# Attention probabilities: split in row layout and transposed by DMA, in place of TensorE transposes followed by a split

## The chip, the core and the metric

The kernel runs on one core of a Trainium2 chip. The metric is device time in microseconds (us), from the first to the last instruction with what lies around them, smaller is better. A core has a matrix engine (TensorE, PE in the profile), a vector engine (VectorE, DVE), an activation engine (ScalarE, ACT), a general engine (GpSimd, POOL), a queue engine that here only issues DMAs (SyncE, SP), and 16 DMA engines that all issued transfers share. Each engine runs its own instruction list in order, and the kernel writes every wait between engines by hand, as a semaphore and a count.

## The reference

A graph attention layer of eight heads, then a mixture of two of eight experts, over 2048 rows of 256 values:

```python
x = x + gnn(layernorm(x))            # q, k, v = x @ Wq, x @ Wk, x @ Wv, read as (8, 2048, 256)
    a = einsum('hnd,hmd->hnm', q, k) * 256 ** -0.5
    a = a + spatial_encoding + edge_encoding      # both are adj
    mask = spatial_encoding == 0.0
    a = where(mask, -1000000.0, a)
    a = softmax(a, axis=-1)
    a = where(mask, 0.0, a)
    out = einsum('hnm,hmd->hnd', a, v); out.transpose(1, 0, 2).reshape(n, 8 * d) @ Wout
x = x + ffn(layernorm(x))            # the gate picks 2 of 8 experts for all rows
```

Everything is float32. The kernel keeps precision by splitting each operand of a matmul into two float16 parts, a high part (the value rounded) and a low part (the rest), and adding the products high by high, high by low and low by high.

## The kernel before

A head has 16 tiles of 128 query rows (NT = 16). One tile with the work on it is called a unit: 128 units over the 8 heads. The head first projects its q, k and v (32 blocks of 12 matmuls) and folds `Wout` into v, which gives `vo`. Then each unit goes through these steps:

- **scores**, PE, lines 462 to 464: four groups g of six matmuls of 512 columns, one PSUM bank each (banks 0 to 3).
- **bias**, DVE, `bias_half`, L889: two instructions of 1024 columns add the masked adjacency row (`bias`, re-read from HBM for each unit after head 0, 1 MB) into `logits` in float32 and take the maximum. Each frees two score banks. L895 negates the maximum.
- **exponential**, ACT, L697, in place over 2048 columns of `logits`.
- **transposes**, PE, `transpose_probs`, L519: per group of 512 columns four 128 by 128 float32 transposes into a PSUM bank (4 or 5).
- **split**, ACT `copy_pT` L703 writes the high half `pT_hi` from that bank, then DVE `split_pT` L900 writes the low half `pT_lo`.
- **weigh**, PE, L530 and L532: per group four pairs of matmuls, `pT_hi` against high and low of `vo` together (512 columns) and `pT_lo` against the high part (256 columns).
- **out**: ACT L708 copies one half of the result, DVE L913 and L916 scale it and add it to `rows`.

The order on PE inside a head is written out by hand. A step is: scores of group g of unit i, the transposes of a group of unit i-2 or i-1, weigh of group g of unit i-2. The weighing of a unit so begins four steps after the last scores of that unit. In head 0 DVE L923 and POOL L399 make the bias from the adjacency matrix, and SP stores it to HBM; in later heads SP's queue loads it back.

## Time and profile before

| | |
|---|---|
| median of 3 runs | 2109.16 us (2107.65 to 2109.99) |
| profiled execution, first to last instruction | 2107.3 us |
| PE busy | 2077.0 us, 99% |
| DVE busy | 1195.5 us, 57% |
| ACT busy | 828.0 us, 39% |
| DMA queue share of 16 engines | 22.3% |
| granted TensorE clock, mean | 0.995 of 2.4 GHz |

The profiled execution's own time outside its span is not given apart; its span lies 1.9 us under the median of the runs. Busy time of an engine is the union of its instructions. Matmuls overlap in the engine, so the mean of one (379 ns for 512 columns) is longer than the distance from one to the next; distances are read from the timeline.

### The profile page before, as it was taken

How to read it: one execution, taken by the hardware profiler on the slowest of the kernel's cores; microseconds unless marked ns; L12 is line 12 of the kernel's file. 1: busy time of each engine (PE TensorE's matmuls, PEld its weight loads, DVE VectorE, ACT ScalarE, POOL GpSimd, SP SyncE). 2: the span in 40 equal slices, each digit the busy share in tenths (PEclk: the TensorE clock that was granted, in tenths of full speed). 3: DMA queues.
4: the chain of work that ended last, by engine and by line, in shares of the span. 5: the costliest groups of instructions: out<-in, count | busy, mean ns of one | idle time of the engine just before them, and what ended most of it. 6: DMA issues, size and time to landing. Idle time of an engine off the chain costs nothing.

```text
span 2107.3 us, 40612 instructions
## 1 busy us (share of the span) xinstructions
PE 2077.0 (99%) x13521; PEld 1363.9 (65%) x13521; DVE 1195.5 (57%) x2358; ACT 828.0 (39%) x1270; POOL 131.6 (6%) x80
## 2 busy tenths in 40 slices
PE   7999999999999999999999999999999999998999
PEld 6566676667666676667666676667666676665666
DVE  7766655555555555555555555555545556666644
ACT  5433444344433444344433343344334343334322
POOL 1444200000000000000000000000000000011200
PEclk9999999999999999999999999999999999999999
DMA  6644202221222202221222202221222102222000
GB/s 209 236 163 171 108 24 100 80 80 45 80 80 80 84 21 100 80 80 45 80 80 81 83 21 98 80 80 45 80 80 89 71 26 94 80 80 81 11 10 21
DMA packets 37278, 170.21 MB, mean 81 GB/s; under 512 B 3444, under 2 KB 15750, under 8 KB 18822
## 3 DMA queue, kind: packets, MB, share of 16 engines
q1 hardware_dynamic: 37254, 169.90, 22.3%
q8 instruction: 14, 0.23, 0.0%
q14 instruction: 10, 0.08, 0.0%
HBM read 151.01 MB, written 18.87 MB: 81 GB/s over the span
## 4 chain that ended last, share of the span: by engine, by line
PE 97%; DVE 2%; issue 1%; ACT 0%; POOL 0%; DVEq 0%; POOLq 0%; ACTq 0%
PE psum L530 21%; PE psum L462 18%; PE psum L464 18%; PE psum L463 18%; PE psum L532 11%; PE psum L519 11%; DVE w_parts L816 0%; DVE pT_lo L1079 0%; PE psum L471 0%; DVE wo_lo L816 0%; DVE pT_hi L1077 0%; DVE w_parts L822 0%; DVE bias L923 0%; DVE vo L878 0%; DVE vT_lo L878 0%
## 5 line engine op out<-in xcount | busy, mean ns | idle before, releaser
L530 PE MATMUL psum<-vo,pT_hi 128*128 128x512 f16 x2048 | 692.9, 379 | 0.2
L703 ACT ACTIVATE pT_hi<-psum 128x512 f16<-128x512 f32 x512 | 301.7, 594 | 784.3 <-PE psum L519 783.9
L532 PE MATMUL psum<-vo,pT_lo 128*128 128x256 f16 x2048 | 558.2, 273 | 0.0
L900 DVE TENSOR_TENSOR pT_lo<-psum,pT_hi 128x512 f16<-128x512 f32 x512 | 352.6, 690 | 356.4 <-ACT pT_hi L703 356.3
L462 PE MATMUL psum<-k_mem,q_mem 128*128 128x512 f16 x1024 | 388.5, 379 | 0.0
L463 PE MATMUL psum<-k_mem,q_mem 128*128 128x512 f16 x1024 | 388.3, 379 | 0.0
L464 PE MATMUL psum<-k_mem,q_mem 128*128 128x512 f16 x1024 | 388.3, 379 | 0.0
L530 PEld LDWEIGHTS psum<-vo,pT_hi 128*128 128x128 f16 x2048 | 200.4, 98 | 183.9 <-DVE pT_lo L900 1.6
L519 PEld LDWEIGHTS psum<-ident,logits 128*128 128x128 f32 x2048 | 253.5, 141 | 93.9 <-DVE pT_lo L900 1.9
L519 PE MATMUL psum<-ident,logits 128*128 128x128 f32 x2048 | 305.9, 273 | 0.0
L697 ACT ACTIVATE logits<-logits,negmax 128x2048 f32<-128x2048 f32 x128 | 255.4, 1995 | 63.5 <-DVE negmax L895 63.5
L889 DVE CUSTOM_DVE_ANT_0 logits<-psum,bias,max_a 128x1024 f32<-128x1024 f32 x128 | 164.2, 1283 | 173.6 <-PE psum L464 173.6
L532 PEld LDWEIGHTS psum<-vo,pT_lo 128*128 128x128 f16 x2048 | 200.4, 98 | 23.0
L462 PE MATMUL psum<-xT_hi,w_parts 128*128 128x256 f16 x768 | 211.3, 275 | 2.0 <-DVE xT_lo L872 2.0
L463 PE MATMUL psum<-xT_lo,w_parts 128*128 128x256 f16 x768 | 211.2, 275 | 0.0
L464 PE MATMUL psum<-xT_hi,w_parts 128*128 128x256 f16 x768 | 211.1, 275 | 0.0
L889 DVE CUSTOM_DVE_ANT_0 logits<-psum,bias 128x1024 f32<-128x1024 f32 x128 | 156.6, 1224 | 81.5 <-PE psum L464 76.0
L464 PEld LDWEIGHTS psum<-k_mem,q_mem 128*128 (+1 forms) x1024 | 100.2, 98 | 121.2 <-issue 0.5
L462 PEld LDWEIGHTS psum<-k_mem,q_mem 128*128 (+1 forms) x1024 | 100.3, 98 | 119.3 <-issue 0.3
L463 PEld LDWEIGHTS psum<-k_mem,q_mem 128*128 (+1 forms) x1024 | 100.3, 98 | 72.4 <-issue 0.3
L392 POOL TENSOR_TENSOR ln_r<-ln_v,minus_half 128x1 f32<-128x1 f32 (+1 forms) x24 | 14.4, 598 | 1635.8 <-DVE ln_v L835 1635.8
L399 POOL TENSOR_TENSOR bias<-bias,adj_raw 128x2048 f32<-128x2048 f32 x16 | 88.6, 5535 | 137.6 <-DVE bias L923 137.6
(116 smaller groups left out, 1940.3 us busy)
## 6 DMA issues: line engine op xcount, KB each, us to landing
bias<-bias_tiles SPq DMA_DIRECT2D x112, 1024.0 KB, 4.8
adj_raw<-in_adj SPq DMA_DIRECT2D x16, 1024.0 KB, 6.8
bias_tiles<-bias SPq DMA_DIRECT2D x16, 1024.0 KB, 4.8
x_raw<-in_x SPq DMA_DIRECT2D x8, 256.0 KB, 2.7
rows<-in_x SPq DMA_DIRECT2D x2, 1024.0 KB, 8.6
logits<-in_L_ffn_w SPq DMA_DIRECT2D x8, 256.0 KB, 3.7
bias<-in_L_ffn_w SPq DMA_DIRECT2D x8, 256.0 KB, 6.5
logits<-in_L_gnn_Wk SPq DMA_DIRECT2D x3, 512.0 KB, 13.4
```

Source lines behind the costliest of these rows:

```text
L392: nc.gpsimd.tensor_tensor(ln_r[:, cols], ln_v[:, cols], minus_half[:, cols], ALU.pow).then_inc(ln_steps, 1)
L399: nc.gpsimd.tensor_tensor(by_position(bias[:, k]), by_position(bias[:, k]), by_column(adj_raw[:, k]), ALU.add).then_inc(bias_made, 1)
L462: nc.tensor.matmul(o, a_hi, b_hi, start=first, stop=False)
L463: nc.tensor.matmul(o, a_hi, b_lo, start=False, stop=False)
L464: return nc.tensor.matmul(o, a_lo, b_hi, start=False, stop=last)
L519: mm = nc.tensor.transpose(pT_bank(g, last_tile)[:, b * P:(b + 1) * P], logits[:, par, g * BANK + b * P:g * BANK + (b + 1) * P], ident[:])
L530: nc.tensor.matmul(bank(OUT0 + par), pT_hi[:, g, sl], vo[:, t].rearrange("p a d -> p (a d)"), start=(t == 0), stop=False)
L532: mm = nc.tensor.matmul(bank(OUT0 + par)[:, D:2 * D], pT_lo[:, g, sl], vo[:, t, 0], start=False, stop=(t == NT - 1))
L697: nc.scalar.activation(logits[:, par], logits[:, par], ACT.Exp, bias=negmax[:, par:par + 1], scale=1.0, accum_out=rowsum[:, par:par + 1]). ...
L703: nc.scalar.activation(pT_hi[:, g], pT_bank(g, last_tile), ACT.Copy).then_inc(pT_hi_ready, 1)
L889: nc.vector.tensor_tensor_reduce(logits[:, par, cols], psum[:, 2 * half:2 * half + 2].rearrange("p b n -> p (b n)"), bias[:, par, cols], 2 ...
L900: nc.vector.tensor_tensor(pT_lo[:, g], pT_bank(g, last_tile), pT_hi[:, g], ALU.subtract).then_inc(pT_split, 1)
```

## The change

The PE transposes of the probabilities go, with their PSUM banks. After the exponential, ACT writes the high parts of the tile in row layout (`copy_p`, two instructions of 1024 columns from SBUF) into `p16[:, 0]`, and DVE the low parts (`split_p`, two of 1024) into `p16[:, 1]`. SP issues one crossbar transpose DMA for the 128 by 2048 float16 high parts and one for the low parts. The source `p16` exists once, so the next unit's copy waits for the transfer of this one's; the target `pT` exists twice.

On PE a unit is weighed ten steps after its first scores (LAG = 10), that is six steps after its last. The first two units of a head are scored ahead, with the v and `vo` projections of the head after them, and the k and q projections are interleaved with the last two weighings of the head before. The bias loads move from SP's queue to ACT's.

```diff
+PT_AHEAD = 8
+LAG = 10
+        p16 = sb("p16", [P, 2, N], F16)
+        pT = sb("pT", [P, 2, 2, NT, P], F16)
...
+            def transpose_tile(unit, par):
+                sp.wait_ge(p_hi_ready, 2 * unit + 2)
+                sp.wait_ge(pT_used, 4 * unit + 4)
+                own_wait(sp)
+                sp.dma_start_transpose(pT[:, par, 0], p16[:, 0]).then_inc(pT_hi_loaded[par], 16)
+                sp.wait_ge(p_split, 2 * unit + 2)
+                own_wait(sp)
+                sp.dma_start_transpose(pT[:, par, 1], p16[:, 1]).then_inc(pT_lo_loaded[par], 16)
...
-            def transpose_probs(g, par, group, last_tile=False):
-                if not last_tile:
-                    pe.wait_ge(pT_split, group + 1)
-                for b in range(4):
-                    mm = nc.tensor.transpose(pT_bank(g, last_tile)[:, b * P:(b + 1) * P],
-                                             logits[:, par, g * BANK + b * P:g * BANK + (b + 1) * P], ident[:])
-                mm.then_inc(pT_ready, 1)
...
+            def weigh(h, u0, k, first_of_four):
+                unit, g = u0 + k // 4, k % 4
+                par = k // 4 % 2
+                if first_of_four:
+                    pe.wait_ge(pT_hi_loaded[par], h * (8 * NT) + 8 * u0 + 16 * (k // 8) + 16)
+                    pe.wait_ge(pT_lo_loaded[par], h * (8 * NT) + 8 * u0 + 16 * (k // 8) + 16)
+                    pe.wait_ge(rows_added, h * NT + unit + 1)
...
+                with pe.Fori(1, NT // 2 - 1) as pair:
+                    for j in range(2, 10):
+                        step_scores(h, 2 * pair, j)
+                        step_weigh(h, 2 * pair, j - LAG)
...
+            def copy_p(h, v, par, q):
+                if h is not None:
+                    act.wait_ge(pT_hi_loaded[1 - par], h * (8 * NT) + 8 * v + 8 * par)
+                    act.wait_ge(p_split, 2 * (h * NT + v))
+                cols = slice(q * HALF, (q + 1) * HALF)
+                nc.scalar.activation(p16[:, 0, cols], logits[:, par, cols], ACT.Copy).then_inc(p_hi_ready, 1)
...
+            def slot(h, v, par, loads, stored=False):          # ACT
+                exp_row(1 - par, h * NT + v - 1)
+                if loads is not None:
+                    load_bias(loads, 1 - par, stored)
+                for q in range(2):
+                    probs(h, v - 1, 1 - par, q)
+                copy_out(1 - par, h * NT + v - 3)
...
+            def split_p(h, v, par, q):                         # DVE
+                dve.wait_ge(p_hi_ready, h * (2 * NT) + 2 * v + q + 1)
+                if not (isinstance(h, int) and isinstance(v, int) and h == v == 0):
+                    dve.wait_ge(pT_lo_loaded[1 - par], h * (8 * NT) + 8 * v + 8 * par)
+                    own_wait(dve)
+                cols = slice(q * HALF, (q + 1) * HALF)
+                nc.vector.tensor_tensor(p16[:, 1, cols], logits[:, par, cols], p16[:, 0, cols],
+                                        ALU.subtract).then_inc(p_split, 1)
...
+            def slot(h, v, par, first, last, masked):
+                if masked:
+                    mask(v + 1, 1 - par, True)
+                split_p(h, v - 1, 1 - par, 0)
+                if last and not (isinstance(v, int) and v == 3):
+                    second_norm(v - 4, par)
+                add_bias(h, v, par, 0, first)
+                split_p(h, v - 1, 1 - par, 1)
+                finish(h, v - 3, 1 - par, last)
+                row_scale(1 - par, h * NT + v - 1)
+                add_bias(h, v, par, 1, first)
```

How PE's list changes in the loop over the units of a head. First one step of before (scores, transposes, the first pair of weigh):

```order
L462 MATMUL psum<-k_mem,q_mem 128x512
L463 MATMUL psum<-k_mem,q_mem 128x512
L464 MATMUL psum<-k_mem,q_mem 128x512
L462 MATMUL psum<-k_mem,q_mem 128x512
L463 MATMUL psum<-k_mem,q_mem 128x512
L464 MATMUL psum<-k_mem,q_mem 128x512
L517 REGISTER_ALU
L519 MATMUL psum<-ident,logits 128x128 x4
L530 MATMUL psum<-vo,pT_hi 128x512
L532 MATMUL psum<-vo,pT_lo 128x256
```

And the same place of the changed kernel, where `pT` is the DMA's target:

```order
L495 MATMUL psum<-k_mem,q_mem 128x512
L496 MATMUL psum<-k_mem,q_mem 128x512
L497 MATMUL psum<-k_mem,q_mem 128x512
L495 MATMUL psum<-k_mem,q_mem 128x512
L496 MATMUL psum<-k_mem,q_mem 128x512
L497 MATMUL psum<-k_mem,q_mem 128x512
L556 MATMUL psum<-vo,pT 128x512
L558 MATMUL psum<-vo,pT 128x256
```

The four transposes between scores and weigh are gone, and nothing takes their place.

SP's list inside a middle head, before: one load of the bias for each unit.

```order
L302 DMA x_raw<-in_x 128x2x256
L337 UNCONDITIONAL_BRANCH
L337 ISA
L342 ISA
L342 DMA bias<-bias_tiles 128x2048
L340 REGISTER_ALU
L342 ISA
L342 DMA bias<-bias_tiles 128x2048
```

And in the changed kernel (`p` is `p16`, printed without its number): two transposing transfers for each unit, both on this queue.

```order
L292 DMA x_raw<-in_x 128x2x256
L353 UNCONDITIONAL_BRANCH
L353 ISA
L324 ISA
L326 DMA_TRANSPOSE pT<-p 128x16x128
L329 DMA_TRANSPOSE pT<-p 128x16x128
L323 ISA
L324 ISA
L326 DMA_TRANSPOSE pT<-p 128x16x128
L329 DMA_TRANSPOSE pT<-p 128x16x128
```

The bias load has left this queue. It stands on ACT's list now, between the exponential and the two copies; this is one unit of it:

```order
L760 ACTIVATE logits,rowsum<-logits,negmax 128x2048
L768 ISA
L768 DMA bias<-bias_tiles 128x2048
L808 ISA
L773 ISA
L774 REGISTER_ALU
L776 ACTIVATE p<-logits 128x1024 x2
L784 ISA
L785 REGISTER_ALU
L786 ACTIVATE out_lo<-psum 128x256
```

ACT's four copies out of PSUM for each unit have become two copies of twice the columns out of SBUF.

## Rows read from the trace of the kernel before

**Rows 1.** The page: engine busy time, and the chain that ended last.
```profile
PE 2077.0 (99%) x13521; PEld 1363.9 (65%) x13521; DVE 1195.5 (57%) x2358; ACT 828.0 (39%) x1270; POOL 131.6 (6%) x80
PE 97%; DVE 2%; issue 1%; ACT 0%; POOL 0%; DVEq 0%; POOLq 0%; ACTq 0%
```

**Rows 2.** PE's timeline: start us, length us, instruction, count.
```profile
602.07 0.38 PE L462 MATMUL psum<-k_mem,q_mem 128*128 128x512 f16 x1
...
602.94 0.38 PE L463 MATMUL psum<-k_mem,q_mem 128*128 128x512 f16 x1
...
603.15 0.38 PE L464 MATMUL psum<-k_mem,q_mem 128*128 128x512 f16 x1
...
603.37 0.60 PE L519 MATMUL psum<-ident,logits 128*128 128x128 f32 x4
...
603.81 0.38 PE L530 MATMUL psum<-vo,pT_hi 128*128 128x512 f16 x1
...
605.11 0.38 PE L462 MATMUL psum<-k_mem,q_mem 128*128 128x512 f16 x1
```

**Rows 3.** Stretches: busy us of each engine, PE clock, DMA share, GB/s.
```profile
300.00:480.00 180.00, 180.00 (x1069) 108.66 (x1067) 94.14 (x191) 68.76 (x103) 0.00 (x0) 1.00 0.23 82
```

**Rows 4.** The page's groups: count, busy us, mean ns, idle before.
```profile
L519 PE MATMUL psum<-ident,logits 128*128 128x128 f32 x2048 | 305.9, 273 | 0.0
L697 ACT ACTIVATE logits<-logits,negmax 128x2048 f32<-128x2048 f32 x128 | 255.4, 1995 | 63.5 <-DVE negmax L895 63.5
L889 DVE CUSTOM_DVE_ANT_0 logits<-psum,bias,max_a 128x1024 f32<-128x1024 f32 x128 | 164.2, 1283 | 173.6 <-PE psum L464 173.6
L889 DVE CUSTOM_DVE_ANT_0 logits<-psum,bias 128x1024 f32<-128x1024 f32 x128 | 156.6, 1224 | 81.5 <-PE psum L464 76.0
```

**Rows 5.** Smaller groups, shapes kept apart, in the same columns.
```profile
L708 ACT ACTIVATE out_lo<-psum 128x256 f32<-128x256 f32 x128 | 49.2, 384 | 99.5 <-PE psum L532 99.5
L713 ACT ACTIVATE w_parts<-logits 128x1024 f16<-128x1024 f32 x8 | 8.4, 1049 | 3.4 <-DMA logits<-in_L_gnn_Wv 3.4
L1079 DVE TENSOR_TENSOR pT_lo<-adj_raw,pT_hi 128x512 f16<-128x512 f32 x64 | 46.3, 724 | 2.2
L913 DVE TENSOR_TENSOR out_sum<-psum,out_lo 128x256 f32<-128x256 f32 x128 | 53.2, 416 | 13.4 <-ACT out_lo L708 13.4
L916 DVE SCALAR_TENSOR_TENSOR rows<-out_sum,rinv,rows 128x256 f32 x108 | 52.3, 484 | 16.3 <-DVE out_sum L913 2.5
L923 DVE TENSOR_SCALAR bias<-adj_raw 128x2048 f32<-128x2048 f32 x16 | 32.8, 2048 | 0.1
L399 POOL TENSOR_TENSOR bias<-bias,adj_raw 128x2048 f32<-128x2048 f32 x16 | 88.6, 5535 | 137.6 <-DVE bias L923 137.6
```

**Rows 6.** DMA in 594 to 618 us: packets, MB, share of 16 engines; issue to landing.
```profile
DMA packets 288, 2.10 MB, mean 87 GB/s; under 512 B 32, under 2 KB 32, under 8 KB 32
q1 hardware_dynamic: 288, 2.10, 23.4%
bias<-bias_tiles SPq DMA_DIRECT2D x2, 1024.0 KB, 4.7
```

**Rows 7.** The same view in 2000 to 2107 us, where output rows are stored.
```profile
DMA packets 1667, 1.62 MB, mean 15 GB/s; under 512 B 128, under 2 KB 1664, under 8 KB 1664
q1 hardware_dynamic: 1664, 1.57, 4.4%
```

**Rows 8.** SP's queue: start us, length us, DMAs issued.
```profile
49.72 1.39 SPq L315 DMA_DIRECT2D rows<-in_x  x2
59.51 0.35 SPq L327 DMA_DIRECT2D bias_tiles<-bias  x1
```

**Rows 9.** Head 0 on DVE's timeline, in the columns of Rows 2.
```profile
73.22 0.15 DVE L895 TENSOR_SCALAR negmax<-max_b 128x1 f32<-128x1 f32 x1
73.31 2.04 DVE L923 TENSOR_SCALAR bias<-adj_raw 128x2048 f32<-128x2048 f32 x1
```

More of the change, by code:

```diff
@@ new lines, in step_scores, with step_weigh, project_kq @@
+            def step_scores(h, u0, j):
+                unit = u0 + j // 4
+                scores(j % 4, h * (2 * NT) + 2 * unit, unit)
+            def step_weigh(h, u0, k):
+                weigh(h, u0, k, k % 4 == 0)
+            def project_kq(h, i):
+                c, n = divmod(i, 2)
+                if i == 2:
+                    pe.wait_ge(logits_ready, h * (2 * NT) + SCORE_BANKS_FREE)
+                if i >= 4:
+                    pe.wait_ge(proj_split, h * PROJ + i - 3 + PROJ_AHEAD)
+                for d in range(DC):
+                    for k in range(DC):
+                        cols = slice(c * RB + d * P, c * RB + (d + 1) * P)
+                        mm = three(bank(KQ_BANKS[i % 4])[:, d * RB:(d + 1) * RB], w_hi[:, 1 + n, k, cols],
+                                   w_lo[:, 1 + n, k, cols], xT_hi[:, k], xT_lo[:, k], k == 0, k == DC - 1)
+                mm.then_inc(proj_ready, 1)
@@ new lines, in head @@
+                if not first:
+                    load_bias(2, 0)
+                for q in range(2):
+                    probs(h, 0, 0, q)
+                if not first:
+                    copy_block(h, vo_block("v", 0))
+                exp_row(1, h * NT + 1)
+                if not first:
+                    load_bias(3, 1)
+                    copy_block(h, vo_block("v", 1))
+                    copy_block(h, vo_block("v", 2))
+                probs(h, 1, 1, 0)
+                if not first:
+                    copy_block(h, vo_block("o", 0))
@@ new lines, in head @@
+                probs(h, 1, 1, 1)
+                if not first:
+                    for i in range(vo_block("o", 0) + 1, PROJ):
+                        copy_block(h, i)
+                slot(h, 3, 1, None if first else 4)
+                with act.Fori(2, NT // 2 - 1) as pair:
+                    for k2 in range(2):
+                        slot(h, 2 * pair + k2, k2, None if first else 2 * pair + k2 + 1)
+                slot(h, NT - 2, 0, None if first else NT - 1)
+                slot(h, NT - 1, 1, None if last else 0, first)
@@ L762, in copy_x2T, with last_outputs @@
+            def last_outputs():
+                exp_row(1, H * NT - 1)
+                for q in range(2):
+                    probs(H - 1, NT - 1, 1, q)
+                copy_out(1, H * NT - 3)
+                for g in range(4):
+                    copy_x2T(g)
+                copy_out(0, H * NT - 2)
+                for g in range(4, 7):
+                    copy_x2T(g)
+                copy_out(1, H * NT - 1)
             def copy_x2T(g):
@@ L774, in _ @@
             head(H - 1, False, True)
-            for g in range(4, 8):
-                copy_x2T(g)
+            last_outputs()
+            copy_x2T(7)
             act.wait_ge(gate_steps, 4)
@@ new lines, in add_bias @@
+            def add_bias(h, v, par, half, first):
+                u2 = h * (2 * NT) + 2 * v
+                if first:
+                    there = bias_made, v + 1
+                else:
+                    there = bias_loaded[par], h * (8 * NT) + 8 * v + (16 - 8 * par - 8 * NT)
+                bias_half(half, par, u2, there)
+            def slot(h, v, par, first, last, masked):
[9 more added lines that the diff above has]
+                add_bias(h, v, par, 1, first)
@@ L978, in head @@
                 else:
-                    with dve.Fori(0, C // 2) as pair:
-                        for n in range(8):
-                            split_proj(h * PROJ + pair * 8, 2 * pair + n // 4, n)
-                bias_half(0, 0, u2, bias_there(0, 0))
-                bias_half(1, 0, u2, None)
+                    split_xT(XT0, xT_hi[:], xT_lo[:], h + 1)
+                    split_p(h - 1, NT - 1, 1, 0)
+                    split_p(h - 1, NT - 1, 1, 1)
+                    finish(h - 1, NT - 3, 1, False)
@@ L1003, in head @@
+                slot(h, 3, 1, first, last, first)
+                with dve.Fori(2, NT // 2 - 1) as pair:
+                    for k2 in range(2):
+                        slot(h, 2 * pair + k2, k2, first, last, first)
                 if not last:
                     head_stats(h + 1)
-                split_pT(2, at + 2)
-                row_scale(0, u3 + 3 * (NT - 2))
-                split_pT(3, at + 3)
-                split_pT(0, at + 4, True)
-                if last:
-                    second_norm(NT - 3, 1)
@@ L1011, in head @@
[L1011 removed]
+                slot(h, NT - 2, 0, first, last, first)
                 if not last:
                     head_rows(h + 1)
[L1014 to L1023 removed]
```

460 lines of the change are left out of this document (251 added, 209 removed).

## Prediction

> **What bounds the kernel now.** I read the page first. PE is busy 2077.0 of 2107.3 us and holds 97% of the chain that ended last [rows 1]: the kernel is one long PE list, and anything taken out of that list that nothing replaces comes off the time. Next the stretch from 300 to 480 us, inside a head: PE is busy all of its 180 us at full granted clock, while DVE is busy 94 and ACT 69 us, about half and a bit over a third, and the DMA engines 0.23 of the time [rows 3]. Then PE's timeline, for the distances between instructions, since the busy time of overlapping matmuls says little: the 305.9 us booked for the transposes [rows 4] is not what they cost.
>
> In one step [rows 2] the first score matmul starts at 602.07 and that of the next step at 605.11, so a step takes 3.04 us (3.033 over several steps). Score matmuls follow each other by 0.215 us (602.94, 603.15, 603.37). From the last score matmul at 603.15 to the first weigh matmul at 603.81 are 0.66 us; without transposes it would be 0.215. Four transposes cost 0.44 us.
>
> **What the change removes from PE.** 2048 transposes in 512 groups [rows 4], 512 x 0.437 = 223.7 us. The step falls from 3.03 to 2.59 us and the unit from 12.13 to 10.37 us. Nothing else in the number of matmuls changes. From the span: 2107.3 - 223.7 = 1883.6 us.
>
> **ACT and DVE.** For each unit ACT has an exponential of 2.0 us plus 0.2 for its sum [rows 4], two copies of 1024 columns from SBUF, for which L713 is the same instruction at 1.05 us, one copy of 0.38 [rows 5], and the issue of one bias load, 0.35 on SP's queue [rows 8]. Together 2.2 + 2.1 + 0.4 + 0.35 = 5.0 us of 10.37. DVE has 1.28 + 1.22 for the bias [rows 4], two splits of 1024 columns (L1079 takes 0.72 for 512 from SBUF, so 1.25 each, at most 1.45), 0.42 + 0.48 for the rows [rows 5] and 0.6 in small instructions: 6.5 us. In head 0 the mask adds 2.05 on DVE: 8.5 us; POOL's 5.5 us [rows 5] fit too. None of the three becomes the bound at 10.37, and work on them is free as long as it isn't late.
>
> **The transposing transfers.** This is the unknown: the trace has none. One moves 128 x 2048 x 2 B = 512 KB, naturally in pieces of 128 columns, 256 B, of which there are 2048, 128 on each DMA engine. The nearest rows bound a piece. Between 594 and 618 us 256 packets of 8 KB took 0.234 x 16 x 24 = 90 us of engine time, 351 ns each [rows 6]. Late in the kernel some 1536 packets of 1 KB took 0.044 x 16 x 107 = 75 us, 49 ns each [rows 7]. The line through both is 42 ns for each KB and 7 ns for each packet, so 17.5 ns for 256 B, and 2.2 us for a transfer. That is the lower bound. If a piece cost what a packet of 1 KB costs it would be 128 x 49 = 6.3 us, the upper bound by rows. Issuing: 128 rows take 0.35 us of SP's queue, 1024 rows 0.70 [rows 8], so about 1.1 us for 2048 pieces, which hides under the transfer. From issue to landing a bias load takes 4.7 us [rows 6], of which 2.8 is the movement (8 packets on each engine at 351 ns), so 1.9 us lie around a transfer.
>
> I take the lower value, 2.2 us, since the pieces differ from measured packets only in size and the measured dependence on size is nearly linear. Call D the time for both transfers of a unit: 4.4 us.
>
> **Is 4.4 us hidden?** Three tests, with the bias load's 2.8 us taken against us each time.
> 1. Engine time for a unit: 4.4 + 2.8 = 7.2 us of 10.37.
> 2. The deadline. Weigh of unit v begins six steps after its last scores, 15.5 us. In that time lie bias half and maximum 1.6, exponential 2.2, two copies 2.1: the high transfer can be issued at 5.9. The second split sits on DVE behind the first bias half of the next unit and ends near 8.7 us. The low transfer lands at 8.7 + 2.2 + 1.9 = 12.8, or 15.6 if the bias load falls on it. Just in time.
> 3. The loop through the target. `pT` exists twice, so the high transfer of v waits for weigh of v-2 to end, and weigh of v waits for the low transfer of v. One weighing of four steps (10.37) and one transfer pair with landing go round in the time of two units: the unit can't be shorter than (10.37 + D + 1.9 + 2.8) / 2 = 9.7 us. Below 10.37.
>
> The single source `p16` adds: the copy of v+1 waits until the high transfer of v has landed (2.1 + 2.2 + 1.9 = 6.2 us round, with the bias load 9.0), and the split of v+1 until the low one has (2.5 + 4.1, or 9.4). Both under 10.37. A late split would hold back the bias half behind it on DVE, and with it the score banks; that is the way by which a late DMA would reach PE twice.
>
> **The ends.** In head 0 two units are scored ahead with no projections after them. The maximum of unit 0 is ready at 73.4 us and the mask takes DVE until 75.4 [rows 9]; then exponential, copies, splits and 4.1 us of transfer put the first weighing near 85, where PE has scores until about 81. I book 4 us. At the end of the last head the low transfer of unit 15 has about 11.5 us of other PE work in front of it and needs 11.5 to 15: 2 us. At the other heads' borders k and q blocks stand in between. Ends: 6 us.
>
> **The sum.** 2107.3 - 223.7 + 6 = 1889.6 of span. The span of the profile lies 1.9 us under the median, so 1891.5, and I say 1891 us.
>
> **A rule that speaks against it.** The trace shows no transposing transfer; what it shows is TensorE's side, 0.44 us for four blocks in a stream [rows 2]. The Trainium skill, "VectorE: DVE Perf Modes", section "The three transpose paths", gives 1309 ns for a 128x128 bf16 block by DMA against 390 ns on TensorE, and advises TensorE where the target may be PSUM. Taken at its word a transfer would take 16 x 1.309 = 21 us, a pair 42, a unit with the bias load some 45 and the kernel some 5700 us, an estimate from the page. Its 390 ns for TensorE against the 110 of this stream show that both are figures of single blocks in isolation, which is why I give the mechanism behind it (rival D) little.
>
> **A second rule, on issue.** By the two rows above, SP's issue hides. "DMA: Bandwidth & Descriptors" of the Trainium skill tells, in a table under the section "Why a DMA increments its semaphore by 16 and not by 1", that earlier sequencers spent 262,144 cycles on 8192 blocks from SBUF to SBUF, one command for each block. With that page's blocks of 16 x 128 and the skill's 1.2 GHz for this engine, a transfer would take 3.4 us, an estimate; by it the sum would be about 1955 us.
>
> **Rivals.**
> - *B, the transfers are late, but PE still gains.* If SP writes a command for each block of rows, or the crossbar slows the pieces, D lies between 5.7 (where test 3 reaches 10.37) and 9.5 (rival C). In the middle, D = 7.6, test 3 gives (10.37 + 7.6 + 4.7) / 2 = 11.3 us; some 112 of the 128 units are in the loop (two of each head are scored ahead), 112 x 0.97 = 109 us, so 2000 us. For it: the deadline of test 2 has no reserve if the bias load collides, and both row bounds, 2.2 and 6.3, lie about as far away. Range 1905 to 2100.
> - *C, the transfers become the bound and the kernel is slower.* It needs a unit of 10.37 + (2109 - 1891)/112 = 12.3 us, so D = 9.5 by either test 1 (9.5 + 2.8) or test 3, that is 4.8 us for a transfer. At the upper bound of the rows D is 12.5, the unit 15.3, and 112 x 4.9 = 553 us go on top: 2444 us. PE then shows idle time before each unit's first weigh matmul, released by the DMA. Against it: it needs a piece of 256 B to cost as much as a packet of 700 B.
> - *D, the pieces pass the crossbar one after the other*, not on 16 engines at once. 2048 x 17.5 ns are 36 us for a transfer and 72 for a pair, the unit 75 us, and the kernel 1891 + 112 x 64 = 9100 us, several times slower. Nothing in the trace speaks for it; every large transfer in it runs on all engines.
> - *E, the change gains nothing because something else was the bound.* Against it: 97% of the chain is PE with waits of a few us.
>
> **How the numbers follow.** A (hidden, 1891; its own range 1875 to 1905) 0.45. B 0.31. C 0.17, a third of it under 2180. D 0.05. E 0.02. Below 1872 I see nothing to gain, since PE's list would have to shrink by more than its transposes. The range 1872 to 2180 holds A, B, E and the cheap part of C, a little over 0.8. A measurement tells this kernel from itself within 0.2%, about 4 us. Faster: A and B, 0.76. Within 0.2%: 0.02. Slower: C and D, 0.22.
>
> **What would show it.** In the changed profile: PE steps inside a head of 2.59 us, units of 10.37 and no idle before weigh (A); idle before the first weigh matmul of a unit, released by `pT`, and units of 10.5 to 12 (B) or above 12.3 (C). The DMA view gives the time to landing of the transposes: 4 us supports A, 5 to 7 B, more C. ACT should be near 5.0 and DVE near 6.5 us a unit. The prediction fails if the crossbar is slower than the bytes say, if the bias load and the transposes hold each other up for longer than their own times, or if the granted clock falls once PE waits.

## The result, and the profile after

The changed kernel takes 2017.36 us (median of 4 runs, 2013.05 to 2019.13), the kernel before 2109.51 us in the runs beside it: ratio 0.9562, with a 95% interval of 0.9549 to 0.9576. It is faster by 92 us. The forecast was 1891 us, faster by 218 us. The direction is right and the time lies in the stated range, but 126 us of the forecast gain did not come. The question is where they went.

The page of the changed kernel, busy time and chain, to be read against [rows 1]:

```profile
PE 1888.7 (94%) x11473; PEld 1131.1 (56%) x11473; DVE 1211.6 (60%) x2102; ACT 799.9 (40%) x1014; POOL 133.3 (7%) x80
PE 72%; DVE 11%; issue 10%; ACT 3%; DMA 3%; ACTq 1%; DVEq 1%; SPq 0%; POOL 0%; POOLq 0%
```

PE's list is shorter by the 2048 transposes and PE is busy 188 us less. But the transposes were to take 223.7 us out of PE's list: PE is busy 35 us longer than 2077.0 - 223.7 = 1853.3 us, for matmuls that did not change. And it was idle 30 us of the span before and is idle 122 us now. These two, 92 us more idle and 35 us more busy, are the whole distance of the span of 2010.9 us to 1883.6 us, the span before less the transposes. DVE has 11% of the chain where it had 2%. DVE is busy no more than before: a sum of its work does not show why it is waited for.

Stretches of the changed kernel. The first answers to [rows 3]; it holds the start of head 1 too, with its projections, and only 15 units. The second is exactly five units in the middle of a head. The other two lie at the border between heads 1 and 2. Columns: stretch, its us, then busy us of PE, PEld, DVE, ACT, POOL, then PE clock, DMA share, GB/s:

```profile
300.00:480.00 180.00, 176.99 (x1033) 101.41 (x1032) 102.06 (x188) 76.85 (x92) 0.69 (x1) 0.99 0.69 166
598.79:650.69 51.90, 51.90 (x282) 27.38 (x281) 30.00 (x55) 22.42 (x26) 0.00 (x0) 1.00 0.82 202
530.00:540.00 10.00, 7.76 (x63) 5.97 (x62) 6.78 (x12) 7.46 (x11) 0.00 (x0) 1.00 0.86 243
540.00:550.00 10.00, 8.03 (x59) 6.07 (x57) 5.61 (x9) 3.54 (x7) 0.00 (x0) 0.83 0.84 161
```

In the five units PE is busy all of the time, DVE 6.0 and ACT 4.5 us in each; at the border PE stands still for about 2 us in each 10.

ACT's exponential in a middle head, one for each unit, and PE's step there, which answers to [rows 2]:

```profile
598.79 2.00 ACT L760 ACTIVATE logits<-logits,negmax 128x2048 f32<-128x2048 f32 x1 [5.19 <-DVE negmax L1007]
609.17 2.00 ACT L760 ACTIVATE logits<-logits,negmax 128x2048 f32<-128x2048 f32 x1 [5.19 <-DVE negmax L1007]
```
```profile
604.39 0.38 PE L497 MATMUL psum<-k_mem,q_mem 128*128 128x512 f16 x1
604.61 0.38 PE L556 MATMUL psum<-vo,pT 128*128 128x512 f16 x1
...
605.91 0.38 PE L495 MATMUL psum<-k_mem,q_mem 128*128 128x512 f16 x1
```

A unit of a middle head takes 609.17 - 598.79 = 10.38 us, and from the last score matmul to the first weigh matmul are 0.22 us where there were 0.66. Here the forecast holds.

The transposing transfers, from the changed kernel's DMA view of the same five units, 598.79 to 650.69 us, which answers to [rows 6]:

```profile
q1 hardware_dynamic: 20772, 5.24, 53.9%
q10 hardware_dynamic: 720, 5.24, 28.5%
bias<-bias_tiles ACTq DMA_DIRECT2D x5, 1024.0 KB, 5.0
pT<-p SPq DMA_TRANSPOSE x10, 4.4
```

Ten transfers took 0.539 x 51.9 = 28.0 us of all engines, 2.8 us each, and a bias load 0.285 x 51.9 / 5 = 3.0 us. A transfer lands 4.4 us after its issue. The values forecast were 2.2 us of movement and 4.1 us to landing.

What PE waits for, from the changed kernel's waits of PE over the whole execution (us in total, times, longest):

```profile
PE psum L495 <- DVE max_a L1001: 41.8, 21, 3.8
PE psum L495 <- DVE vT_lo L1022: 17.6, 11, 2.2
PE psum L495 <- DVE vo L1022: 10.7, 7, 2.4
PE psum L504 <- DVE x_norm L962: 7.9, 1, 7.9
```

The fourth stood in the kernel before too. The first is the score matmul that waits for its banks, which the bias half on DVE frees. It occurs 21 times in 128 units, eleven times (26.8 us) in head 0 and ten times (15.0 us) in the last head. In heads 1 to 6 PE waits only for the splits of v's projection, the second and third line. So the loss is not spread over the units. SP loads the next head's `x_raw` once in each head, which gives the length of a head; the changed kernel's SP timeline:

```profile
285.35 0.62 SPq L292 DMA_DIRECT2D x_raw<-in_x  x1
497.76 0.41 SPq L292 DMA_DIRECT2D x_raw<-in_x  x1
712.66 0.40 SPq L292 DMA_DIRECT2D x_raw<-in_x  x1
```

A head takes 212.4 to 214.9 us, where 236.6 less the sixteen units' transposes, 16 x 1.75 = 28.0, gives 208.6. So there are some 5 us of loss at each border, 35 to 40 in all, and the rest lies in head 0 and in the last head.

### The profile page after: what moved, and what is told of

Read it like the earlier page. It is cut to its first block, busy times and chain, and to the rows that moved or that the text cites. A ratio compares the mean times of both kernels' runs of the same rounds, so it can differ in the third digit from the quotient of the medians.

```text
span 2010.9 us, 33138 instructions
## 1 busy us (share of the span) xinstructions
PE 1888.7 (94%) x11473; PEld 1131.1 (56%) x11473; DVE 1211.6 (60%) x2102; ACT 799.9 (40%) x1014; POOL 133.3 (7%) x80
## 4 chain that ended last, share of the span: by engine, by line
PE 72%; DVE 11%; issue 10%; ACT 3%; DMA 3%; ACTq 1%; DVEq 1%; SPq 0%; POOL 0%; POOLq 0%
PE psum L556 18%; PE psum L495 15%; PE psum L497 15%; PE psum L496 15%; PE psum L558 9%; DMA pT<-p 3%; DVE logits L1001 3%; DVE p L1016 3%; ACT p L776 2%; ACT logits L760 1%; DVE rows L1039 1%; DVE vo L1022 0%; DVE w_parts L928 0%; PE psum L504 0%; DVE out_sum L1035 0%
## 5 line engine op out<-in xcount | busy, mean ns | idle before, releaser
L556 PE MATMUL psum<-vo,pT 128*128 128x512 f16 x2048 | 702.6, 383 | 5.3 <-DMA pT<-p 3.0
L1016 DVE TENSOR_TENSOR p<-logits,p 128x1024 f16<-128x1024 f32 x256 | 367.6, 1439 | 385.9 <-ACT p L776 357.6
L558 PE MATMUL psum<-vo,pT 128*128 128x256 f16 x2048 | 563.3, 275 | 0.0
L495 PE MATMUL psum<-k_mem,q_mem 128*128 128x512 f16 x1024 | 392.8, 384 | 49.3 <-DVE max_a L1001 41.8
L497 PE MATMUL psum<-k_mem,q_mem 128*128 128x512 f16 x1024 | 392.8, 384 | 0.0
L496 PE MATMUL psum<-k_mem,q_mem 128*128 128x512 f16 x1024 | 392.5, 383 | 0.0
L556 PEld LDWEIGHTS psum<-vo,pT 128*128 128x128 f16 x2048 | 202.3, 99 | 248.6 <-issue 17.7
L776 ACT ACTIVATE p<-logits 128x1024 f16<-128x1024 f32 x256 | 257.3, 1050 | 26.6 <-ACT logits L760 21.6
L558 PEld LDWEIGHTS psum<-vo,pT 128*128 128x128 f16 x2048 | 202.3, 99 | 71.5 <-issue 1.9
L495 PEld LDWEIGHTS psum<-xT_hi,w_parts 128*128 128x128 f16 (+1 forms) x768 | 76.1, 99 | 39.6 <-DVE vT_lo L1022 21.3
L901 ACT ACTIVATE adj_raw<-psum,b1T 128x512 f32<-128x512 f32 x64 | 44.0, 687 | 117.0 <-PE psum L497 116.2
```

What stands on the lines that cost most here:

```text
L495: nc.tensor.matmul(o, a_hi, b_hi, start=first, stop=False)
L496: nc.tensor.matmul(o, a_hi, b_lo, start=False, stop=False)
L497: return nc.tensor.matmul(o, a_lo, b_hi, start=False, stop=last)
L556: nc.tensor.matmul(bank(OUT0 + par), pT[:, par, 0, t], vo[:, t].rearrange("p a d -> p (a d)"), start=(t == 0), stop=False)
L558: mm = nc.tensor.matmul(bank(OUT0 + par)[:, D:2 * D], pT[:, par, 1, t], vo[:, t, 0], start=False, stop=(t == NT - 1))
L776: nc.scalar.activation(p16[:, 0, cols], logits[:, par, cols], ACT.Copy).then_inc(p_hi_ready, 1)
```

## Experiments

Each ratio is to the kernel before, with its 95% interval in brackets. The changed kernel, which most experiments edit, stands at 0.9562, and each of its differences below is to 2017.36 us.

**Was PE's term right?** The kernel before with one of four transposes, copied four times, so that DVE and ACT keep their work (weigh then uses the first block of probabilities four times):

```diff
-                for b in range(4):
+                for b in range(1):
                     mm = nc.tensor.transpose(pT_bank(g, last_tile)[:, b * P:(b + 1) * P],
```

> The kernel before, with one of four transposes on PE in each group; ACT's copy and DVE's split read the one block four times, so their work stays as it is (the output is not attention's). It prices the term that I took from PE's timeline: 512 groups x 3 x 0.109 = 167 us less, to about 1942, if PE is the only bound throughout, in head 0 and the last head too. Rival: the kernel before had hidden bounds as well, and gains clearly less than 160.

Measured 1955.2 us, 0.9268 [0.9252, 0.9283]: 154 us gained of 167, with 10.1 us of new waits for the low half. PE is busy 1912.2 us there, 164.8 less than before, so PE's transposes were worth what [rows 2] said.

**Head 0.** DVE's timeline in head 0 of the changed kernel, and the additions of POOL, which add the adjacency values to the mask of a coming unit:

```profile
166.97 2.04 DVE L1046 TENSOR_SCALAR bias<-adj_raw 128x2048 f32<-128x2048 f32 x1 [0.33 <-issue]
170.29 5.41 DVE L1016 TENSOR_TENSOR p<-logits,p 128x1024 f16<-128x1024 f32 x1 [1.27 <-ACT p L776]
175.62 1.21 DVE L1001 CUSTOM_DVE_ANT_0 logits<-psum,bias 128x1024 f32<-128x1024 f32 x1
...
176.76 1.22 DVE L1016 TENSOR_TENSOR p<-logits,p 128x1024 f16<-128x1024 f32 x1
```
```profile
169.09 5.52 POOL L407 TENSOR_TENSOR bias<-bias,adj_raw 128x2048 f32<-128x2048 f32 x1 [8.77 <-DVE bias L1046]
183.13 5.52 POOL L407 TENSOR_TENSOR bias<-bias,adj_raw 128x2048 f32<-128x2048 f32 x1 [8.52 <-DVE bias L1046]
```

Both splits are the same instruction. The first takes 5.41 us and ends at 175.70, 1.09 us after the addition's end at 174.61; the second takes 1.22. The first split stands on DVE ahead of the bias half that frees the score banks, and the additions follow each other at 183.13 - 169.09 = 14.04 us, the unit of head 0. The mask at 166.97 costs nothing here: it lies in the time in which DVE waits for ACT's copy, of which 1.27 us are left. First the addition is made to start after the splits:

```diff
+                    pool.wait_ge(p_split, 4 * c + 2 * k - 2)
                 nc.gpsimd.tensor_tensor(by_position(bias[:, k]), by_position(bias[:, k]),
```

> POOL's addition in head 0 (5.5 us for each unit) waits until both splits of the unit before are done, so that it no longer runs beside a split. Nothing else is moved. Theory P (a split, which reads two operands from SBUF, stands still while POOL works: 5.3 us in place of 1.23, and the unit of head 0 takes 14.0): the split in head 0 falls to about 1.23 us, the unit to 10.4 to 10.8, the kernel by 45 to 55 us to about 1965. Rival Q (head 0 is slow because SP's queue holds the bias store, the adjacency load and two transposes, DMA engines busy 0.6 to 1.0): the unit stays near 14 and the kernel within 8 us of 2017, or gets slower, since the store is issued later.

Measured 2024.63 us, 0.9602 [0.9586, 0.9618], slower than the changed kernel. Another instruction of DVE with two operands in SBUF now stood beside the addition (DVE and POOL of that kernel):

```profile
178.31 1.22 DVE L1023 TENSOR_TENSOR p<-logits,p 128x1024 f16<-128x1024 f32 x1
...
180.11 5.37 DVE L1046 SCALAR_TENSOR_TENSOR rows<-out_sum,rinv,rows 128x256 f32 x1 [0.24 <-DVE out_sum L1042]
```
```profile
179.68 5.52 POOL L408 TENSOR_TENSOR bias<-bias,adj_raw 128x2048 f32<-128x2048 f32 x1 [9.48 <-DVE p L1023]
```

The split is back at 1.22 us and the 0.48 us of `rows` has become 5.37. The expected gain of 45 to 55 us did not come, and the unit of head 0 grew to 14.9 to 15.0 us: the hold-up had moved to another instruction. That a DVE instruction ends 0.3 to 1.1 us after POOL's is seen again.

Then the reverse, an idle-running POOL addition in the middle heads, which have none (14 units of heads 1 to 6, on data that nobody reads):

```diff
+                        pool.wait_ge(negmax_ready, h * NT + 2 * c + k + 1 + BIAS_SLOTS)
+                        nc.gpsimd.tensor_tensor(by_position(adj_raw[:, 0]), by_position(adj_raw[:, 1]),
+                                                by_column(adj_raw[:, 1]), ALU.add).then_inc(pool_spare, 1)
```

> The suspected cost added where it was not: in heads 1 to 6, for 14 of 16 units, POOL does an addition of head 0's form and size on memory that nobody reads, started when the maximum is ready. No DMA is added. Theory P: split of the first half grows from 1.23 to over 5 us there, units from 10.37 to about 13.7, the kernel by 6 x 13 x 3.4 = about 260 us to 2280. Rival Q: POOL's work is free, 2017.

Measured 2120.08 us, 1.004 [1.0025, 1.0054]: 103 us slower than the changed kernel, by instructions that no other engine waits for. DVE and POOL of that kernel:

```profile
616.29 3.09 DVE L1024 TENSOR_TENSOR p<-logits,p 128x1024 f16<-128x1024 f32 x1 [3.60 <-ACT p L784]
```
```profile
612.78 5.51 POOL L416 TENSOR_TENSOR adj_raw<-adj_raw 128x2048 f32<-128x2048 f32 x1 [6.43 <-DVE negmax L1015]
```

The addition ends at 618.29, the split at 619.38. The addition started earlier against the split than in head 0, so it held it up for 1.9 us and not for 4.2, and the slowdown was less than the 260 us expected. The unit there is 11.9 us, which is the loop of 10.0 us found below, plus 1.9. What an addition costs is the overlap.

With the addition put on DVE itself behind the mask:

> POOL's addition in head 0 is gone; DVE makes it right behind the mask (two more microseconds for each unit). What the two runs before showed: an instruction of DVE with two operands in SBUF doesn't begin to work until POOL's addition has ended, whichever it is (the split, or in the delayed form the scaled rows, 5.3 us). Theory P: with no POOL work left no such instruction waits; mask and addition together (4.3 us) are a little longer than the gap in which DVE waits for exponential and copy (3.6), so the unit of head 0 is 10.6 to 11.0 in place of 14.0, and the kernel gains 40 to 48 us, to about 1972. Rival Q (SP's queue and the DMA engines set head 0): the unit stays above 13 and the kernel within 10 us of 2017.

Measured 1997.59 us, 0.9474 [0.9458, 0.949], a gain of 19.8 us. The expectation was 40 to 48. The addition took 3.9 us on DVE, not the 2.2 estimated, and the unit of head 0 was 12.4 to 12.7 us.

With POOL's addition behind `rows` (it then waits for `rows_added`):

> As the first run on POOL, but the addition in head 0 waits until the scaled rows of the slot are written, the last DVE instruction in it with two operands in SBUF; the next one, the first split of the following unit, comes 5.7 us later if the unit takes 10.37, and POOL needs 5.5. Theory P (each DVE instruction with two SBUF operands waits for POOL's addition, and nothing else slows head 0): split at 1.23 us and rows at 0.48 us, the unit of head 0 10.4 to 10.8 in place of 14.0, the kernel 42 to 50 us less, about 1971. Rival Q (the queue and the DMA engines take over once DVE is free): the unit stays above 12, less than 25 us gained.

Measured 1987.05 us, 0.9425 [0.9409, 0.9442], a gain of 30.3 us of the 42 to 50 expected, with a unit of 12.0 us. Split and rows have their own lengths (DVE of that kernel), and the mask has taken their place beside an addition that ran from 165.01 to 170.54:

```profile
164.38 0.48 DVE L1048 SCALAR_TENSOR_TENSOR rows<-out_sum,rinv,rows 128x256 f32 x1 [0.24 <-DVE out_sum L1044]
...
165.30 1.28 DVE L1010 CUSTOM_DVE_ANT_0 logits<-psum,bias,max_a 128x1024 f32<-128x1024 f32 x1 [0.17 <-issue]
...
166.83 5.59 DVE L1055 TENSOR_SCALAR bias<-adj_raw 128x2048 f32<-128x2048 f32 x1
172.34 1.22 DVE L1025 TENSOR_TENSOR p<-logits,p 128x1024 f16<-128x1024 f32 x1
```

The bias half at 165.30 reads PSUM and one SBUF tile, lies wholly beside the addition, and keeps its 1.28 us.

Each mend left something of DVE beside an addition, so the possibility remained that SP's queue and the transfers set head 0's pace. So the addition was left out (the adjacency values are then missing from the logits):

```diff
-                    nc.gpsimd.tensor_tensor(by_position(bias[:, k]), by_position(bias[:, k]),
-                                            by_column(adj_raw[:, k]), ALU.add).then_inc(bias_made, 1)
```

(The 16 additions of that expectation's head 0 are miscounted there as 64; the page of before has 16 of them.)

> The changed kernel with POOL's addition of the adjacency values to the mask left out in head 0 (the bias is the mask alone; 64 additions of 5.52 us gone). Theory P (head 0 is slow because DVE instructions wait for the end of POOL's addition): the first split of head 0 is back at about 1.2 us and nothing else of DVE rises in its place, the unit falls from 14.0 to 10.4 to 10.8 us, head 0 ends some 45 to 55 us sooner, and the kernel takes 1960 to 1975 us. Rival Q (head 0's bias loads, bias stores and transposing transfers on SP's queue set its pace once DVE is free): the unit stays at 12 us or more and the kernel takes 1985 to 2010 us.

Measured 1965.41 us, 0.9323 [0.9308, 0.9339]: 52.0 us gained. SP's timeline of that kernel:

```profile
163.12 6.26 SPq L326 DMA_TRANSPOSE pT<-p  x1
...
174.12 6.08 SPq L326 DMA_TRANSPOSE pT<-p  x1
...
184.91 5.91 SPq L326 DMA_TRANSPOSE pT<-p  x1
```

The unit is 11.0 and 10.8 us. The last 0.4 to 0.6 us belong to the transfers, as the trace reads: an issue of the high parts takes 6 us right behind the 1 MB store and load of head 0, the low transfer stands behind it on the queue, and DVE waits about 2 us for the source. So contention with POOL was what set head 0's pace, and the transfers are a second, smaller bound behind it.

**The last head and the loop of DVE and ACT.** In the last head DVE does the second layer norm too. The norm is moved ahead of the first split, into the time in which DVE waits for ACT's copy:

```diff
-                split_p(h, v - 1, 1 - par, 0)
                 if last and not (isinstance(v, int) and v == 3):
                     second_norm(v - 4, par)
+                split_p(h, v - 1, 1 - par, 0)
```

> In the last head DVE normalises a finished tile (1.3 us of small instructions) ahead of the first split, in the 3.6 us in which it waits for the exponential and the copy, and no longer behind it. Theory L (a closed loop on DVE's list, maximum - exponential - copy - first split - first bias half - second split - rows - second bias half - maximum, 10.0 us long in the middle heads and 12.5 us in the last, sets the unit there): the unit of the last head falls from 12.5 to about 11.2 and the kernel by 12 x 1.3 = 14 to 17 us, to about 2002. Rival (the last head waits for transfers or for POOL's small power instruction): no change.

Measured 1999.46 us, 0.9483 [0.9467, 0.9499]: 17.9 us gained without a single instruction less. The unit of the last head fell from 12.66 us (ACT's exponentials at 1701.02 and 1713.68) to 11.34 (1696.17 and 1707.51). So the same work on DVE costs its full length in one place and nothing in another, 2 us away. The norm has two parts, and the other 1.3 us (statistics of the tile, behind `rows`) stayed where it was: 10.0 + 1.3 = 11.3.

Why 10.0: this is DVE in one unit of a middle head of the changed kernel.

```profile
598.60 0.15 DVE L1007 TENSOR_SCALAR negmax<-max_b 128x1 f32<-128x1 f32 x1
602.49 1.23 DVE L1016 TENSOR_TENSOR p<-logits,p 128x1024 f16<-128x1024 f32 x1 [3.74 <-ACT p L776]
603.64 1.22 DVE L1001 CUSTOM_DVE_ANT_0 logits<-psum,bias 128x1024 f32<-128x1024 f32 x1
...
604.78 1.22 DVE L1016 TENSOR_TENSOR p<-logits,p 128x1024 f16<-128x1024 f32 x1
...
606.56 0.48 DVE L1039 SCALAR_TENSOR_TENSOR rows<-out_sum,rinv,rows 128x256 f32 x1 [0.22 <-DVE out_sum L1035]
...
607.65 1.28 DVE L1001 CUSTOM_DVE_ANT_0 logits<-psum,bias,max_a 128x1024 f32<-128x1024 f32 x1 [0.34 <-PE psum L497]
...
608.98 0.15 DVE L1007 TENSOR_SCALAR negmax<-max_b 128x1 f32<-128x1 f32 x1
```

From one `negmax` to the next are 10.38 us. In 3.7 of them DVE waits while ACT, which had waited for `negmax`, makes the exponential and the first copy; only 0.34 (0.49 in the next unit) are a wait for PE. Without that wait the round takes 9.9 to 10.0 us. To test this loop, three quarters of weigh's low-part matmuls were left out (the low parts are then mostly missing from the sum), which takes PE to about 9.07 us a unit:

```diff
+                    if t % 4 == 3:
+                        mm = nc.tensor.matmul(bank(OUT0 + par)[:, D:2 * D], pT[:, par, 1, t], vo[:, t, 0],
```

> Leaves out three of four weigh matmuls with the low parts (so the low parts' share of the output is mostly missing): 12 x 0.108 = 1.3 us less PE work for each unit, everything else as in the changed kernel. Theory L (behind PE's 10.37 us stands a closed loop of DVE and ACT of 10.0 us): the unit of the middle heads stops at 10.0, PE gets idle time before the scores, released by DVE's maximum; heads 0 and 7 don't change; the kernel gains 6 x 13 x 0.35 = 27 us and a little at the borders, to 1980 to 1992. Rival (PE is the only bound in the middle heads): the unit falls to 9.07, 6 x 14 x 1.3 = 110 us or more, to below 1905.

Measured 1975.94 us, 0.9367 [0.9351, 0.9383]. ACT's exponentials of that kernel:

```profile
607.17 2.00 ACT L761 ACTIVATE logits<-logits,negmax 128x2048 f32<-128x2048 f32 x1 [5.60 <-DVE negmax L1008]
617.23 2.00 ACT L761 ACTIVATE logits<-logits,negmax 128x2048 f32<-128x2048 f32 x1 [5.47 <-DVE negmax L1008]
```
PE's largest wait there:

```profile
PE psum L495 <- DVE max_a L1002: 107.3, 76, 5.1
```

The unit stops at 10.06 us (10.2 the next), with ACT and DVE far from full, and PE waits for `max_a` 76 times, where the changed kernel has 21.

**The head borders.** The changed kernel at a border, SP's and DVE's timelines:

```profile
535.87 5.41 SPq L329 DMA_TRANSPOSE pT<-p  x1
541.59 1.86 SPq L326 DMA_TRANSPOSE pT<-p  x1
```
```profile
543.53 1.23 DVE L1016 TENSOR_TENSOR p<-logits,p 128x1024 f16<-128x1024 f32 x1 [3.97 <-DMA pT<-p]
544.67 0.68 DVE L1022 SCALAR_TENSOR_TENSOR vo<-psum,vo 128x512 f16<-128x512 f32 x1
```

ACT issued a bias load at 534.66. The low transfer of unit 0 fell on it: its issue took 5.41 us where 1.8 is usual there, it landed 7.7 us after its start, and the split of unit 1 waited 3.97 us for the source. The split of v's projection, `vo`, stands behind it on DVE, and PE waited for that (2.0 us). Two ways to take the wait away. One is a second source, in the tile that the adjacency rows leave free after head 0:

```diff
+        second = adj_raw[:, 0].bitcast(F16).rearrange("p (a n) -> p a n", a=2)
+        def source(par, i, alone):
+            return second[:, i] if par == 1 and not alone else p16[:, i]
```

> From head 1 on the row-layout halves of odd units lie in memory of their own (that of the adjacency rows, free after head 0), so that copy and split wait for the transfers of the unit before last. Theory S (at each head's border DVE's split of unit 1 waits 4.0 us for the low transfer of unit 0, vo's split stands behind it, PE stops 2 us and runs at half clock for some us after): the wait goes, each border gains 2 to 4 us, seven borders 14 to 28 us, to 1990 to 2003. Rival: the border is lost to the chain of ACT copies and DVE splits themselves (PE also stops 2.2 us for v's first split, before that wait): under 7 us gained. In the loop over units neither expects a change.

Measured 1990.61 us, 0.944 [0.9424, 0.9456]: 26.8 us gained, with heads of 209.9 to 213.2 us. The slow issue is still there (5.54 us at 533.39), but nothing waits for it: DVE's waits for the transfers fell from 27.0 to 2.3 us.

The other keeps one source and issues the bias load behind the copies:

```diff
-                if loads is not None:
-                    load_bias(loads, 1 - par, stored)
                 for q in range(2):
                     probs(h, v - 1, 1 - par, q)
+                if loads is not None:
+                    load_bias(loads, 1 - par, stored)
```

> The bias load stands behind ACT's two copies and no longer ahead of them, and at a head's border the loads for units 2 and 3 stand behind the copies of unit 1. Theory T (at the border the low transfer of unit 0 lies under the bias load of unit 3 and takes 7.7 us in place of 4.4, which makes DVE's wait of 4.0 us there): that transfer lands in 4.4 to 5 us, DVE's wait shrinks by 2 to 3 us, and each border gains about 1 to 2 us, 7 to 14 us in all, to about 2006. Rival: the load now collides with the high transfers in the loop, or is late for the bias half of its unit: 0 to 20 us slower.

Measured 1994.66 us, 0.9452 [0.9437, 0.9468]: 22.7 us, more than expected, with 3.5 us of such waits on DVE. Either alone takes away most of it, so the collision and the single source are one loss and not two.

**Together.** `dve_add`, `norm_first` and `two_sources` in one kernel:

> Three mends together: DVE adds the adjacency rows in head 0, the normalisation stands ahead of the split in the last head, and odd units have source memory of their own from head 1 on. If the three causes are separate, their gains add up: 2017 - 45 - 17 - 26 = about 1929. If two of them share a cause, less.

Measured 1961.19 us, 0.9295 [0.928, 0.9311]: 56.2 us, where their own gains are 19.8 + 17.9 + 26.8 = 64.5 and the expectation was 88. With `pool_after_rows` in place of `dve_add`:

> POOL's addition behind the scaled rows, normalisation ahead of the split, own source memory for odd units from head 1 on. If the three causes are separate: 2017 - 46 - 17 - 26 = about 1928.

Measured 1953.78 us, 0.9268 [0.9252, 0.9283]: 63.6 us, where their own gains are 30.3 + 17.9 + 26.8 = 75.0. Next, in that kernel, the first bias half was moved ahead of the first split, so that nothing of the split stands in the score banks' way, and one split of the projection ahead of unit 0's second split at the border:

```diff
                 add_bias(h, v, par, 0, first)
+                split_p(h, v - 1, 1 - par, 0)
                 split_p(h, v - 1, 1 - par, 1)
```

> As the run before it, and two steps to shorten the closed loop of DVE and ACT: in a slot the first bias half stands ahead of the first split (the half needs the scores only), so that it falls into the wait for exponential and copy; and at a border v's first split stands ahead of unit 0's second. Theory L: the unit of the last head falls from 11.3 to about 10.4 (12 x 0.9 = 11 us), the stop of 2.2 us at each border shrinks by 1.1 (8 us): about 1910. Rival: the first bias half waits for PE's scores and now holds back the split and with it the transfers: slower than the run before it.

Measured 1930.27 us, 0.9153 [0.9138, 0.9168], with heads of 208.6 to 210.2 us after head 0. Its exponentials in the last head:

```profile
1646.76 2.00 ACT L778 ACTIVATE logits<-logits,negmax 128x2048 f32<-128x2048 f32 x1 [5.80 <-DVE negmax L1029]
1657.13 2.00 ACT L778 ACTIVATE logits<-logits,negmax 128x2048 f32<-128x2048 f32 x1 [5.81 <-DVE negmax L1029]
```

The unit is 10.37 us there, PE's own length, though DVE does the same work as when it was 12.66. The step gained 23.5 us where 19 were expected; the 1910 us in all were missed because `best` itself stands at 1954 and not at 1928. The last kernel adds the late bias load to it:

> The fastest version so far (1930 us) with the bias load of the next unit started behind the copies of the transposed pieces as well. Theory (the head borders lose time because the transfer of the low parts runs beside a bias load): what of this is left after the first split was moved ahead is small, so 1920 to 1930 us, border idle of PE under 2 us. Rival (the later bias load comes late for its own unit once the order of the split is changed): PE waits for the bias, 1935 to 1960 us.

Measured 1929.51 us, 0.9149 [0.9133, 0.9164], the same. These two are the fastest kernels here, 87 to 88 us faster than the changed kernel. The page of `best3`:

```profile
PE 1861.7 (97%) x11473; PEld 1124.0 (58%) x11473; DVE 1196.7 (62%) x2102; ACT 798.5 (41%) x1014; POOL 131.4 (7%) x80
```

PE is busy 97% of the span, against 94% in the changed kernel, and DVE is as busy as ever.

## Why the prediction was off

The direction was right, and so was the size of what PE loses. The steps in their order:

- **What the change removes from PE**, 223.7 us and 10.37 us a unit: right. The unit in middle heads is 10.38 us, and `few_transposes` gave 154 of 167 us with nothing else changed.
- **The transposing transfers**, the unknown on which most of the text and all rivals but one were spent: the outcome was right, the term was too small. A transfer moves for 2.8 us and not 2.2, and its issue takes 1.5 to 2.6 us where rows gave 1.1. (The line through the two row values has a slope of 43 ns for each KB and 6 ns for each packet, not 42 and 7, which changes little.) Time to landing, 4.4 us against 4.1, was close. D is then 5.6 us, just under the 5.7 at which rival B begins, and the DMA engines are busy 0.82 of a unit where 7.2 / 10.37 = 0.69 was forecast; that the stretch of 300 to 480 us shows 0.69 too is chance, since it holds the projections of head 1. So that PE waited for a transfer only once, for 3.0 us, was nearer to luck than the text says. Rivals B, C and D did not happen. The Trainium skill's 1309 ns for a block by DMA ("VectorE: DVE Perf Modes", "The three transpose paths") would have made 21 us of a transfer of 16 blocks, an estimate from the page; the measured 4.4 us to landing decides against using it for whole tiles.
- **"None of the three becomes the bound at 10.37, and work on them is free as long as it isn't late"**: this failed. The busy sums were on the safe side (forecast ACT 5.0 and DVE 6.5 us a unit; the five units give 22.42 / 5 = 4.5 and 30.00 / 5 = 6.0). But the engines' lists close a loop: maximum, exponential (2.2), first copy, first split, bias half, second split, rows, the other bias half, maximum. Apart from a wait of 0.3 to 0.5 us for PE its parts follow one another without slack, and DVE's own waiting for ACT, 3.7 us, is part of it. It comes to 10.0 us, and `less_weigh` shows it as the floor at 10.06. So in middle heads it fits by 0.3 us, and almost nothing can be added to it outside DVE's wait: the two parts of the second norm, 1.3 us each, made 12.66 us of the last head's units, and POOL's hold-up of 4.0 to 4.2 us made 14.0 of head 0's. The 8.5 us for DVE in head 0 compared a sum with 10.37 where a chain had to be compared. `best2` shows the same from the other side: with the order on DVE changed so that work falls into the wait, the last head's unit is 10.37 us.
- **"POOL's 5.5 us fit too"**: the same step failed a second time. They fit in time but they run beside DVE's instructions, and hold up those of the kinds in the last section. The trace of before had it, DVE beside POOL:

```profile
56.19 4.15 DVE L816 SCALAR_TENSOR_TENSOR wo_lo<-logits,wo_hi 128x1024 f16<-128x1024 f32 x1 [0.26 <-ACT wo_hi L713]
...
61.46 1.21 DVE L816 SCALAR_TENSOR_TENSOR wo_lo<-logits,wo_hi 128x1024 f16<-128x1024 f32 x1
```
```profile
53.72 5.53 POOL L399 TENSOR_TENSOR bias<-bias,adj_raw 128x2048 f32<-128x2048 f32 x1 [10.18 <-DVE bias L923]
```

The same split took 4.15 us beside the addition, which ended at 59.25, and 1.21 us after it. I read means of groups, and the mean hid it. This was worth 52.0 us (`no_add`).
- **The two loops through the single source**, 9.0 us for the copy and 9.4 for the split with a bias load beside them: they hold inside a head, where copy and split don't wait. At the border two exponentials are 6.2 us apart (528.42 and 534.59), not 10.4, and the low transfer took 7.7 us to land where the text allows 4.1 + 2.8 = 6.9. I booked 0 there. Worth 23 to 27 us (`late_bias`, `two_sources`).
- **The ends**, 6 us: the last head's 18 us (`norm_first`) weren't in it.
- **The clock** was named as a way to fail and had no term in the sum. After a stop of 3.49 us in head 0, PE's matmuls of 512 columns start at 0.38 us and go on at 0.63 from 164.16 to 167.15 us, where the granted clock is 0.50, the lower level of 1.2 GHz. The mean granted clock is 0.978 in the changed kernel and 0.995 before; on the two spans that is 2010.9 x 0.022 - 2107.3 x 0.005 = 34 us (an estimate), about the 35 us by which PE is busy longer. It follows from the stops, so it isn't a cause beside them: without POOL's addition (`no_add`) PE is busy 15 us less.

The single mends give 52.0 + 17.9 + 26.8 = 96.7 of the 126 us, each with its part of the clock. They aren't quite additive (64.5 against 56.2 in `combo`), so this is an account by size and not to the microsecond. `best2`, which keeps all work, gets 87 us. Its head 0 still has the mask beside POOL's addition, and there PE also waits 9.5 us for transfers, in six waits. The remaining 30 us between the mends and the forecast were not taken apart.

## What to carry to other kernels

When the bounding engine is relieved, compare the new distance with the longest closed loop through the other engines' ordered lists, its waits for each other included, and not with their busy sums: here DVE, busy 6.0 us of 10.38, had 0.3 us to spare. Look at single instructions beside each POOL instruction, not at group means, before calling POOL's work free. Test a loop through a single buffer at the stage where its users stand closest, here the head border, with the other transfers that run there.

## What the runs showed of the hardware

- **POOL's tensor addition holds up some DVE instructions until it ends.** While a 5.5 us addition of two SBUF operands ran on POOL, those DVE instructions that are named next ended after its end: the split of 1024 columns (two SBUF operands) went from 1.23 to 5.41, the `rows` instruction from 0.48 to 5.37 and the mask (one SBUF tensor, 2048 columns) from 2.04 to 5.59 us. The bias halves, which read PSUM and one SBUF tile, kept 1.28 (`pool_after_rows` for the mask and the bias half, `pool_late` for `rows`). The Trainium skill, "SBUF — State Buffer", section "Who interferes with whom", says that an instruction of DVE with two SBUF inputs and one of GpSimd that reads SBUF exclude each other for their whole length, and that one with a single SBUF input is free of it unless it runs in a two-port mode. The trace agrees for the split, the rows and the bias halves. The mask has one SBUF input and was held up; whether it ran in such a mode no run here shows.
- **A crossbar transpose of 128 by 2048 float16 occupies all 16 DMA engines for 2.8 us**, almost as long as a plain load of twice its bytes (3.0 us for 1 MB in the same stretch). Its issue on SP's queue is the sensitive part: 1.5 to 2.6 us in the middle of a head, 5.4 to 6.6 us where a load of 1 MB had been issued 1.1 to 1.3 us before (535.87 after 534.66 in the changed kernel, 544.21 after 543.08 in `late_bias`, 163.12 after 161.84 in `no_add`).
- **The same addition of 2048 float32 columns takes 3.9 us on DVE** (`dve_add`), where the mask, an instruction of that size with one operand, takes 2.04.
